# A three-layer graph GRU on one core: x added to the result by an accumulating DMA, and the first and last items in another order

## What was changed

1. `place_x` (SP) copies x of groups 0 to 14 from one DRAM tensor into the output, DRAM to DRAM, at steps 3, 5, 7, ...; nothing is waited for. `add_result` (POOL) issues a DMA with an add that puts the result on top of it. `with_x` and its load go for these groups; `new_state` of layer 3 is one instruction that needs no x. POOL waits in its queue for the state and for the landing of x.
2. Group 15 keeps a direct store. Its x is loaded into `x_last`, and `with_x` now adds it to `kept` (z times the old state) ahead of the item's `fresh_part`.
3. `ORDER` starts (1,0) (1,1) (1,2) (2,0) (1,3) (2,1) (3,0), and its rounds are (1, g), (2, g-2), (3, g-3). State (1,2) goes through DRAM instead of PE. A state whose next layer comes three items later (`SOON`: (1,0), (2,0), (2,14), (2,15)) is turned one step earlier, after gate r on PE, and copied after `fresh_part` on DVE.
4. In the setup, ACT scales the rows of gate n, DVE makes the low parts of nodes 0 and 1 (POOL did), and the constants come before them. `turn_first` of groups 1 to 3 comes after gate z. `NORM_LATE` is gone. In the step without a new item (m = 48) DVE runs `reset_part` ahead of `new_state`.

```diff
-ORDER = ([(1, 0), (1, 1), (1, 2), (1, 3), (2, 0), (2, 1), (1, 4), (2, 2), (3, 0), (1, 5), (2, 3), (3, 1)]
+ORDER = ([(1, 0), (1, 1), (1, 2), (2, 0), (1, 3), (2, 1), (3, 0)]
...
-BOUNCED_STATES = [(1, g) for g in range(3, GROUPS - 1)]
+BOUNCED_STATES = [(1, g) for g in range(2, GROUPS - 1)]
...
-            def load_x_turned(g):
-                wait_before(sp, s_with_x, g - SLOTS + 1)
-                sp.dma_start(x_turned[:, g % SLOTS, :], x_f[:, g, :]).then_inc(s_xt[g % SLOTS], 16)
+            def place_x(g):
+
+                if g == GROUPS - 1:
+                    sp.dma_start(x_last[:, :], x_f[:, g, :]).then_inc(s_xt[g % SLOTS], 16)
+                else:
+                    sp.dma_start(out[:, g, :], x_f[:, g, :]).then_inc(s_xt[g % SLOTS], 16)
...
+                for what in at_step(TURN, m):
+                    if what in SOON:
+                        turn(what)
                 for g in at_step(TURN0, m):
-                    turn_first(g)
+                    if g not in TURN0_AT_END:
+                        turn_first(g)
                 if it is not None:
                     input_part_z(it)
+                for g in at_step(TURN0, m):
+                    if g in TURN0_AT_END:
+                        turn_first(g)
...
-                else:
-
-                    dve.wait_ge(s_with_x, g + 1)
+                elif g < GROUPS - 1:
                     wait_before(dve, s_store[g % SLOTS], g // SLOTS * 16)
                     dve.scalar_tensor_tensor(out=result[:, g % SLOTS, :], in0=kept[:, n % 2, :], scalar=1.0 / H_SCALE,
-                                             in1=ps_n[n % 2][:, :], op0=ALU.mult, op1=ALU.add).then_inc(s_state, 1)
+                                             in1=ps_n[n % 2][:, :], op0=ALU.mult, op1=ALU.subtract).then_inc(s_state, 1)
+                else:
+                    dve.wait_ge(s_with_x, 1)
+                    wait_before(dve, s_store[g % SLOTS], g // SLOTS * 16)
+                    dve.tensor_tensor(result[:, g % SLOTS, :], kept[:, n % 2, :], ps_n[n % 2][:, :],
+                                      ALU.subtract).then_inc(s_state, 1)
...
-                if b2 is not None:
-                    if b2[0] == LAYERS:
-                        with_x(b2)
+                if b2 is not None and it is not None:
                     new_state(b2)
                 if b1 is not None:
                     reset_part(b1)
+                if b2 is not None and it is None:
+                    new_state(b2)
...
+            def add_result(g):
+                pool.wait_ge(s_state, done(LAYERS, g))
+                pool.wait_ge(s_xt[g % SLOTS], (g // SLOTS + 1) * 16)
+                pool.dma_start(out[:, g, :], result[:, g % SLOTS, :], accum_op=ALU.add).then_inc(s_store[g % SLOTS], 16)
...
                 if b1 is not None:
                     kept_part(b1)
+                if b2 is not None and b2[0] == LAYERS and b2[1] < GROUPS - 1:
+                    add_result(b2[1])
```

More of the change, by code:

```diff
@@ L205, in turns @@
         def turns(what):
-            return count(lambda i: i in TURNED_STATES, what)
+            return [i for i in TURN_USERS if i[0] > 0].index(what) + 1
         def part(layer, g, c):
@@ L289, in read_back, with store_last @@
                                  ).then_inc(landed(what)[0], 16)
[L291 removed]
+            def store_last():
+                g = GROUPS - 1
                 sp.wait_ge(s_state, done(LAYERS, g))
[L293 removed]
+                sp.dma_start(out[:, g, :], result[:, g % SLOTS, :]).then_inc(s_last, 16)
             def step(m, back):
@@ L297, in step @@
                     read_back(what)
-                if back[2] is not None and back[2][0] == LAYERS:
-                    store(back[2][1])
+                if back[2] == (LAYERS, GROUPS - 1):
+                    store_last()
                 for what in at_step(FLIP, m):
@@ L440, in step @@
                     hidden_parts(it)
-                if b3 is not None and b3 in TURNED_STATES:
-                    turn(b3)
+                for what in at_step(TURN, m):
+                    if what not in SOON:
+                        turn(what)
                 if b1 is not None:
@@ L537, in step @@
                 for g in at_step(NORM_A, m):
-                    if g not in NORM_LATE:
-                        normalise(g, (0, 1) if NORM_B[g] > m else range(GPG))
+                    normalise(g, (0, 1) if NORM_B[g] > m else range(GPG))
                 for g in at_step(NODES0_HI, m):
@@ L741, in step @@
                         mean_and_variance(g)
+                for g in at_step(STATS_A, m):
+                    if STATS_B[g] > m:
+                        norm_stats(g, range(2))
                 for g in at_step(ADJACENCY, m):
                     adjacency(g)
-                if b3 is not None and b3 in TURNED_STATES:
-                    turned_nodes(b3)
+                for what in at_step(TURN, m):
+                    if what not in SOON:
+                        turned_nodes(what)
                 if b1 is not None:
+                    if b1 == (LAYERS, GROUPS - 1):
+                        with_x(b1)
                     fresh_part(b1)
+                for what in at_step(TURN, m):
+                    if what in SOON:
+                        turned_nodes(what)
+                for g in at_step(NODES0_LO, m):
+                    if g in LOW_BY_VECTOR:
+                        nodes0_lo(g)
                 for g in at_step(TURN0, m):
@@ L765, in _ @@
             weights_lo(Z)
-            gate_constants()
             each(step)
```

80 lines of the change are left out of this document (44 added, 36 removed).

## The program it belongs to

```python
h = relu(layernorm(x))                      # x: 64 graphs x 128 nodes x 128 features
A = (adj != 0)                              # adj: 64 x 128 x 128
for i in range(3):
    m = h @ weight[i]
    aggr = einsum('bst,bsd->btd', A, m)     # sum over the source nodes
    gi, gh = aggr @ w_ih.T + b_ih, h @ w_hh.T + b_hh
    r, z = sigmoid(gi_r + gh_r), sigmoid(gi_z + gh_z)
    n = tanh(gi_n + r * gh_n)
    h = (1 - z) * n + z * h
return x + h
```

## Where the time went without the edit

| | us |
|---|---|
| median of 3 runs | 260.37 (260.21 to 260.62) |
| the profiled execution | 258.25 |
| its span, first to last instruction | 256.4 |
| DMA engines busy in the span, q1 (SP's queue) | 47.7% |
| granted TensorE clock, mean of the span | 0.989 |

### Profiler output for the unedited kernel

The page is one execution under the profiler, slowest core; times in us unless marked ns, Lnnn a source line. Parts: engine busy times, 40 slices in busy tenths (PEclk is TensorE's granted clock), DMA queues, the critical chain, the costliest instruction groups (busy, mean ns, idle before and its releaser), DMA issues.

```text
span 256.4 us, 4690 instructions
## 1 busy us (share of the span) xinstructions
PE 232.9 (91%) x1479; PEld 119.1 (46%) x1479; DVE 213.3 (83%) x429; ACT 179.6 (70%) x311; POOL 162.2 (63%) x177
## 2 busy tenths in 40 slices
PE   7677787999999999999999999999999999999951
PEld 3333353555444544545454554454454545545510
DVE  2985798799989898998989898979799685775773
ACT  2577759798878786969778687868584856746531
POOL 1965799699758587685958585858464553434230
PEclk9999999999999999999999999999999999999995
DMA  6823332117868575757566566464555626020112
GB/s 240 318 68 118 121 132 70 58 23 209 117 162 196 99 165 112 152 131 140 146 123 162 97 170 106 93 110 111 124 99 132 121 41 123 0 84 3 43 43 80
DMA packets 74281, 29.75 MB, mean 116 GB/s; under 512 B 52624, under 2 KB 64528, under 8 KB 74256
## 3 DMA queue, kind: packets, MB, share of 16 engines
q1 hardware_dynamic: 73968, 28.85, 47.7%
q10 hardware_dynamic: 288, 0.59, 0.6%
HBM read 19.21 MB, written 10.22 MB: 115 GB/s over the span
## 4 chain that ended last, share of the span: by engine, by line
DVE 46%; PE 31%; ACT 7%; issue 6%; POOL 6%; DMA 2%; DVEq 1%; POOLq 0%
DVE ps_n L673 9%; DVE flipped L717 8%; DVE u L659 5%; DVE state L684 5%; ACT ps_n L510 5%; DVE ps_n L698 4%; DVE result L690 4%; PE ps_n L322 3%; DVE ps_n L666 3%; PE ps_turn L419 3%; DVE stats L625 3%; PE ps_n L411 2%; PE ps_n L409 2%; PE ps_n L410 2%; PE ps_n L326 2%
## 5 line engine op out<-in xcount | busy, mean ns | idle before, releaser
L826 POOL TENSOR_TENSOR kept<-z_sb,state 128x512 f32<-128x512 f32 x48 | 61.0, 1270 | 72.4 <-ACT z_sb L496 66.3
L510 ACT ACTIVATE ps_n<-ps_n,w_hid_sb,back_scale 128x512 f32<-128x512 f32 x48 | 35.9, 748 | 54.1 <-PE ps_n L411 54.1
L673 DVE SCALAR_TENSOR_TENSOR ps_n<-z_sb,ps_n 128x512 f32<-128x512 f32 x48 | 33.2, 691 | 22.3 <-ACT ps_n L510 22.1
L496 ACT ACTIVATE z_sb<-ps_z,gate_bias,back_scale 128x512 f32<-128x512 f32 x48 | 37.2, 776 | 4.3 <-PE ps_z L326 4.3
L503 ACT ACTIVATE r_sb<-ps_r,gate_bias,back_scale 128x512 f32<-128x512 f32 x48 | 37.0, 770 | 1.1 <-PE ps_r L326 1.1
L832 POOL TENSOR_TENSOR parts<-state,parts 128x512 f16<-128x512 f32 x32 | 37.4, 1170 | 0.0
L666 DVE SCALAR_TENSOR_TENSOR ps_n<-ps_n,bhn_scaled,r_sb 128x512 f32<-128x512 f32 x48 | 36.0, 750 | 0.0
L659 DVE SCALAR_TENSOR_TENSOR u<-ps_u,u 128x512 f16<-128x512 f32 x48 | 32.6, 680 | 4.0 <-ACT u L516 4.0
L478 ACT ACTIVATE normed<-x_all,shift,inv_std 128x128 f32<-128x128 f32 x64 | 27.5, 492 | 8.6 <-POOL shift L806 8.5
L516 ACT ACTIVATE u<-ps_u 128x512 f16<-128x512 f32 x48 | 28.8, 599 | 0.4 <-PE ps_u L367 0.4
L366 PE MATMUL ps_u<-adj_one,nodes 128*128 128x128 f16 x192 | 26.6, 219 | 0.3 <-DVE nodes L704 0.3
(11 more groups left out here) (102 smaller groups left out, 534.8 us busy)
## 6 DMA issues: line engine op xcount, KB each, us to landing
bounce<-flipped SPq DMA_DIRECT2D x92, 64.0 KB, 1.8
x_all<-in_x_n SPq DMA_DIRECT2D x16, 256.0 KB, 3.2
adj_int<-in_adj SPq DMA_DIRECT2D x16, 256.0 KB, 3.3
x_turned<-in_x_f SPq DMA_DIRECT2D x16, 256.0 KB, 3.0
out_h<-result SPq DMA_DIRECT2D x16, 256.0 KB, 2.9
nodes<-bounce SPq DMA_DIRECT2D x48, 64.0 KB, 3.1
parts<-bounce SPq DMA_DIRECT2D x11, 256.0 KB, 3.0
w_in_sb<-in_w_in ACTq DMA_DIRECT2D x1, 384.0 KB, 4.4
```

The costliest lines, as they stand in the source:

```text
L496: act.activation(z_sb[:, n % 2, :], ps_z[n % 2][:, :], ACT.Sigmoid, bias=gate_bias[:, Z:Z + 1], scale=back_scale[:, Z:Z + 1]).then_inc(s_z, 1)
L510: act.activation(bank[:, :], bank[:, :], ACT.Tanh, bias=bias_ih[:, NN:NN + 1], scale=back_scale[:, NN:NN + 1]).then_inc(s_tanh, 1)
L673: dve.scalar_tensor_tensor(out=ps_n[n % 2][:, :], in0=z_sb[:, n % 2, :], scalar=1.0, in1=ps_n[n % 2][:, :], op0=ALU.subtract, op1=ALU.mult ...
L826: pool.tensor_tensor(kept[:, n % 2, :], z_sb[:, n % 2, :], state[:, layer - 1, g % SLOTS, :], ALU.mult).then_inc(s_kept, 1)
```

## Expected

PE, busy 91%, was taken as the bound, with 5.6 us of middle waits for layer-3 results and 8.7 in the beginning. Beginning -3.0, middle -4.0, end -2.0 sum to -9.0: 260.37 to 251.4 us, range 248.5 to 257.

## Measured

The edit saved 3.5% of the run time.

The changed kernel takes 251.29 us (250.49 to 251.39), the kernel before 260.29 on the same chip: a ratio of 0.9651, 95% interval 0.9623 to 0.968. 251.4 was forecast. The profiled execution took 251.39, its span 249.1 against 256.4. So on the profile 7.3 us of span went, not the forecast 9.0, and the medians fell by 9.0 all the same.

A forecast was written before the change was run, and what follows sets the result against it.

The forecast's parts named there:

- Beginning, forecast -3.0: Steps 0 to 8: new order and setup save 3.0 us, cut from a hand count of -3.7; bounds +1 to -5.
- Step 5: Beginning: PE waits 1.5 us for the late turn of (2,0), with ACT held by 2.4 us of layer-norm work.
- Middle, forecast -4.0: Steps 9 to 46: all 14 waits for layer-3 results go (-5.6), late turns +1.4, state (1,3) +0.2.
- the two late turns: Steps 45 and 46: turns of (2,14) and (2,15), copied after `fresh_part`, cost 0.7 us each, +1.4.
- The 0.2 set down for the way of state (1,3): Early rounds: its way through DRAM starts about 1 us later in relation to its user, +0.2 us.
- SP loses 15 stores ... gets 15 copies ...: zero: SP's queue: 15 stores, their waits and 16 loads give way to 15 copies without a wait, at no cost.
- POOL's issue, taken at 1.2: Each round, POOL's issue of the accumulating DMA takes 1.2 us, within over 4 us free, so costs zero.
- Rival C: POOL's issue holds DVE's copy of turned nodes; beyond 1.6 us each of 13 rounds loses; 263 at 2.5; chance 0.12.
- rivals A to D: Besides Rival A and Rival C: B, slow last add, 253.3 us, chance 0.1; D, half the middle's 5.6 stays, 254.2, 0.1.
- End, forecast -2.0: Step 47 gains 0.2, the last stretch 1.8 us, the add of (3,14) landing last at 254.6; bounds 0 to 2.6.
- I keep this distance: The median of the runs stays 2.1 us above the profiled execution, as in the kernel before.
- Rival A: Beginning: the new order brings nothing, late copies and ACT's load hand back the setup's gain; 254.4 us, chance 0.18.

The follow-up runs named there:

- the setup alone: Kernel before with the new setup only (ACT scales gate n's rows, constants earlier, DVE makes nodes 0's low part), order and x as before: 258.35 us, ratio 0.9967.
- x in `kept`: Changed kernel, but DVE adds every group's x to `kept` and SP stores results, without DRAM copy or adding DMA: 248.27 us, ratio 0.9558.
- x only: Kernel before with the new handling of x alone (DRAM copy, POOL's add), order and setup as before: 250.82 us, ratio 0.9667.

## Afterwards

### Why the prediction was right, and where it was not

- **Beginning, forecast -3.0 (hand count -3.7):** -3.55. The hand count over four queues was nearer than the cut that I made for collisions; first aggregate 12.91 (12.8 foretold), though the setup alone did not bring it there (13.42), so the reason that I gave for this term isn't shown. Step 5, foretold with 1.5 us of stall, has 2.1 (6.84 long).
- **Middle, forecast -4.0:** -1.66. Its DVE and PE side is right: without x's traffic the middle is 172.6, and the two late turns cost 0.66 and 0.67. The 0.2 set down for the way of state (1,3) is not to be seen there. The step that failed is "SP loses 15 stores ... gets 15 copies ...: zero" with "DMA share in the middle is 0.53, so there is room". A share is a mean over 177 us; what counts is one landing at a given moment. The read of group 5 had 0.2 us to spare before (4.5 of 4.7); the first add and the copy of x, now issued just ahead of it, made it 5.9 of 4.6. What I put at zero costs 2.6 us, which rivals A to D did not hold.
- **POOL's issue, taken at 1.2:** 0.93, and 0.70 to the next instruction. No engine waits for it. The low part behind it grows by 0.28, unforeseen, and no wait of another engine shows it.
- **Rival C** fell on its premise: no copy was held, not even with two issues in a row. The Trainium skill (SBUF — State Buffer, "Who interferes with whom") also says that a DVE instruction with at most one input from SBUF, outside the two-port modes, does not contend with GpSimd. This copy reads PSUM and stays at 692 ns at most: the trace agrees, and I had weighed the rule on two-port modes without asking whether the copy is in one.
- **End, forecast -2.0:** -2.1. The last landing took 5.35 us, where I took 1.2 + 4.0. Against a plain store at the end ("x in `kept`", 11.3) the add still costs 0.7.
- **From profile to median, "I keep this distance" of 2.1:** it vanished; the changed kernel's profiled time lies 0.1 above its median. This assumption failed too. The span lacks 1.7 of the forecast 9.0 (2.3 in the middle, less what the beginning and the end gained over the forecast), and the time outside the span grew from 1.85 to 2.3, so the profiled execution fell by 6.9. The lost distance of 2.2 makes good for both. That the forecast of 251.4 meets the measured 251.29 is luck: two misses that cancel.
- **Rival A** (the order brings nothing) was wrong for the beginning, yet near the truth for the whole: what order and setup gain up to step 9 is spent in the middle, which is 171.38 in "x only" and 175.25 after the change.

### What to carry to other kernels

Before a transfer is moved off an engine's path into DRAM traffic, list the transfers that someone waits for, with their slack, and ask what runs beside each; a mean DMA share doesn't tell. Adding x into a buffer that waits for a slower engine anyway cost nothing in the middle and 0.6 us once at the beginning, while letting the DMA add it cost 2.7 us of span more. If a median and its profiled execution differ, compare the spans and mean clocks of all runs before carrying the difference over to another kernel.

### What the runs showed of the hardware

- An accumulating DMA of 256 KB onto DRAM lands after 4.7 us (4.1 to 6.1), the same without the add, onto another tensor, after 3.3, and takes 2.8% against 1.1% of the 16 engines' span for a MB.
- After 2.6 us without work TensorE's last three matmuls ran at half the clock in two executions, and at the full clock in the profile of before; with idle matmuls in the gap, at the full clock. The Trainium skill (TensorE: Matmul & The Clock Gate, Part 1) says that activity on the engine is what releases the throttle. The filled gap agrees with it, but one execution is no proof, as before kept the full clock over the same gap unfilled.
